# Last iteration of a graph and LSTM kernel: edge columns picked by matmul, residual added by TensorE

**Trace summary.** One profiled execution on the slowest core, in us unless ns is written; L12 is line 12 of the kernel. 1 busy time (PEld: TensorE's weight loads), 2 busy tenths in 40 slices (PEclk: granted clock), 3 DMA queues, 4 the chain that ended last, 5 costly groups with the idle time before them and its releaser, 6 DMA issues.

```text
span 525.0 us, 7579 instructions
## 1 busy us (share of the span) xinstructions
PE 461.2 (88%) x2512; PEld 396.9 (76%) x2512; DVE 374.7 (71%) x957; ACT 358.1 (68%) x729; POOL 92.0 (18%) x110
## 2 busy tenths in 40 slices
PE   8969999999999999998999978999879989822561
...
DVE  3485685667876878689869766798577788971536
ACT  3352599878668988568779874777898866850403
...
PEclk9999999999999999999999997999989988975767
...
GB/s 245 193 44 22 21 20 120 4 38 11 13 60 78 24 2 1 0 2 65 117 103 39 2 0 1 0 23 121 100 81 1 1 0 2 122 103 96 0 1 80
DMA packets 31642, 25.67 MB, mean 49 GB/s; under 512 B 2530, under 2 KB 27492, under 8 KB 31348
## 3 DMA queue, kind: packets, MB, share of 16 engines
...
## 4 chain that ended last, share of the span: by engine, by line
PE 64%; DVE 15%; ACT 9%; issue 4%; DMA 4%; POOL 3%; POOLq 0%; SPq 0%; DVEq 0%; ACTq 0%
PE ps L938 12%; PE ps L939 11%; PE ps L940 11%; PE ps L983 6%; PE ps L987 6%; PE ps L984 6%; ACT gates L550 4%; PE ps L1077 2%; DVE stats L807 2%; PE ps L1117 2%; DMA x_in<-x 1%; PE ps L1110 1%; PE ps L1125 1%; DVE res L930 1%; PE ps L1096 1%
## 5 line engine op out<-in xcount | busy, mean ns | idle before, releaser
L550 ACT ACTIVATE gates<-ps,lbias 128x256 f32<-128x256 f32 (+3 forms) x312 | 160.5, 569 | 34.2 <-PE ps L987 33.2
L514 POOL TENSOR_TENSOR rstd<-rstd,half_c 128x4 f32<-128x4 f32 x32 | 34.1, 1066 | 297.3 <-DVE rstd L813 297.3
L938 PE MATMUL ps<-h_t,wl_s 128*128 128x256 f32 (+3 forms) x240 | 81.4, 339 | 2.4 <-DVE h_t L864 1.5
L940 PE MATMUL ps<-h_t,wl_s 128*128 128x256 f32 (+3 forms) x240 | 79.7, 332 | 0.0
L939 PE MATMUL ps<-h_t,wl_s 128*128 128x256 f32 (+3 forms) x240 | 79.5, 331 | 0.0
L983 PE MATMUL ps<-rec,wl_s 128*128 128x256 f32 (+3 forms) x192 | 59.8, 317 | 4.0 <-ACT rec L640 3.1
L558 ACT ACTIVATE res<-res,shift,rstd 128x128 f32<-128x128 f32 x120 | 49.4, 484 | 16.2 <-POOL shift L519 15.9
L984 PE MATMUL ps<-rec,wl_s 128*128 128x256 f32 (+3 forms) x192 | 59.3, 315 | 0.0
L628 ACT ACTIVATE gates<-cell 128x512 f32<-128x512 f32 (+2 forms) x88 | 45.2, 525 | 16.7 <-DVE cell L762 14.6
L987 PE MATMUL ps<-rec,wl_s 128*128 128x256 f32 (+3 forms) x192 | 53.4, 319 | 3.1 <-DVE rec L800 3.1
L938 PEld LDWEIGHTS ps<-h_t,wl_s 128*128 128x128 f32 x240 | 45.7, 190 | 9.0 <-DVE h_t L864 2.1
(11 more groups left out here) (155 smaller groups left out, 1028.7 us busy)
## 6 DMA issues: line engine op xcount, KB each, us to landing
...
```

What stands on the lines that cost most here:

```text
L514: pool.tensor_tensor(r, r, half_c[:, 0:1].broadcast_to([128, G]), ALU.pow).then_inc(S[done], 1)
L550: act.activation(gates[:, s, g, 0:w], gate_bank(p, t, k, i, g)[:, 0:w], ACT.Tanh if g == GG else ACT.Sigmoid, bias=lbias[:, 0, p - 1, g:g ...
L938: mm(o, l[HI], r[HI], start=start, stop=False)
L940: return mm(o, l[LO], r[HI], start=False, stop=stop)
```

**Old kernel.**

- time, median of 3 (lowest, highest): 523.9 us (523.21, 525.56)
- profiled execution: its time, its span: 526.83 us, 525.0 us
- PE, PEld busy: 461.2 us (88%), 396.9 us (76%)
- DVE, ACT, POOL busy: 374.7 us (71%), 358.1 us (68%), 92.0 us (18%)
- mean granted clock: 0.945
- chain that ended last: PE 64%, DVE 15%, ACT 9%, issue 4%, DMA 4%, POOL 3%

**Computes.**

```python
h = relu(adj @ (x @ Wg0 + bg0)); h = relu(adj @ (h @ Wg1 + bg1))     # per batch entry
for p in 1..4:                                   # LSTM over windows of p tokens
    last = lstm_last(Wih[p-1], Whh[p-1], bih[p-1], bhh[p-1], windows(h, p))
    h[:, arange(512 // p) * p + p - 1] = last
x1 = layernorm(x + h)
Xq, Xv = x1 @ W_lin.T, x1 @ W_val.T              # 4 heads of 32
e = sum_d(leaky_relu(Xq[:, src] + Xq[:, dst], 0.2) * a) + log(adj[src, dst] + 1e-8)
attn = segment_softmax(e, src)                   # 256 edges (src, dst)
Y = segment_sum(attn * Xv[:, dst], src)          # the edges' nodes are 0..63
out = layernorm(x1 + Y @ W_out.T)
```

**Modification.** For iterations 0 to 2 the edge part stays. In iteration 3:

- PUT, G, GS and the transposes are gone. VectorE builds `pick` (job SG): for each chunk a 128 x 512 matrix, whose right half is 1 where the token is the edge's `dst` and whose left half is that plus 1 where it is `src`. x1 is split in two fp32r parts (XH on ScalarE; XL on GpSimd, for chunk 3 on VectorE in halves). TensorE multiplies them by `pick`, chunks 0 to 2 in jobs GM, chunk 3 in GX, into four banks.
- O starts with two matmuls of the identity with the two parts of x1. The statistics and the normalisation read the bank, and VectorE's addition into `res` is gone.

The set-up makes the edge ends of all partitions (`ends`), a rounded identity and the node numbers. The lists of all engines are new throughout, those of iterations 0 to 2 also.

```diff
@@ edge_ranks, edge_selections, edge_keys (set-up)
+                dve.wait_ge(S["ld_ident"], 32)
+                dve.tensor_copy(ident_r[:, :], ident[:, :])
+                    link(TS(spread_dst[:, k, :], C(C_ONES, C_ONES + 128), edge_f[:, 2 + k:3 + k], None, ALU.mult))
+                dve.tensor_copy(ends[:, :, :].rearrange("p n e -> p (n e)"), both)
@@ gpsimd
+                elif kind == "XL":
+                    c = int(at)
+                    pool.wait_ge(S["x1_high"], N["x1_high"][at, i])
+                    pool.tensor_tensor(x1_s[:, LO, c, :].rearrange("p (b d) -> p b d", b=G), res[:, :, c, :],
+                                       per_batch(x1_s[:, HI, c, :]).bitcast(f32), ALU.subtract)\
+                        .then_inc(S["x1_low"], 1)
@@ scalar
-                    ins = act.activation(res[:, b, k, :], res[:, b, k, :], ACT.Identity,
+                    ins = act.activation(res[:, b, k, :], (out_sum(k, i) if n else res[:, :, k, :])[:, b, :], ACT.Identity,
...
+                elif kind == "XH":
+                    c = int(at)
+                    if (at, i) in N["x1_norm"]:
+                        act.wait_ge(S["x1_norm"], N["x1_norm"][at, i])
+                        act.activation(per_batch(x1_s[:, HI, c, :]), res[:, :, c, :], ACT.Copy)\
+                            .then_inc(S["x1_high"], 1)
+                    else:
+                        for h in range(2):
+                            act.wait_ge(S["x1_done"], h + 1)
+                            act.activation(per_batch(x1_s[:, HI, c, :])[:, 2 * h:2 * h + 2, :],
+                                           res[:, 2 * h:2 * h + 2, c, :], ACT.Copy).then_inc(S["x1_high"], 1)
@@ vector
-                    statistics(1, int(at), "out_summed", "stats2", i)
+                    statistics(1, int(at), "out_full" if i == last else "out_summed", "stats2", i)
...
+                elif kind == "SG":
+                    c = int(at)
+                    dve.wait_ge(S["z_full"], max(N["z_full"][str(b), i] for b in (2, 3)))
+                    if c == 0:
+                        dve.wait_ge(S["ld_node"], 16)
+                    link(TS(pick[:, c, E:2 * E], ends[:, 1, :], node[:, c:c + 1], None, ALU.is_equal))
+                    dve.scalar_tensor_tensor(pick[:, c, 0:E], ends[:, 0, :], node[:, c:c + 1],
+                                             pick[:, c, E:2 * E].bitcast(f32), ALU.is_equal, ALU.add)\
+                        .then_inc(S["picked"], 1)
+                elif kind == "XL":
+                    for h in range(2):
+                        dve.wait_ge(S["x1_high"], N["x1_high"][at, i] - 1 + h)
+                        ins = TT(x1_s[:, LO, int(at), 2 * h * D:(2 * h + 2) * D].rearrange("p (b d) -> p b d", b=2),
+                                 res[:, 2 * h:2 * h + 2, int(at), :],
+                                 per_batch(x1_s[:, HI, int(at), :])[:, 2 * h:2 * h + 2, :].bitcast(f32), ALU.subtract)
+                        ins.then_inc(S["x1_rest"], 1)
@@ tensor
+            def pick_edges(c, b, i):
+
+                for hl in (HI, LO):
+                    ins = mm(bank(("GM", "0", i), b), x1_s[:, hl, c, b * D:(b + 1) * D], pick[:, c, :],
+                             start=(c == 0 and hl == HI), stop=(c == 3 and hl == LO))
+                return ins
...
-                    for c in range(EC):
-                        mm(bank(job, 0)[:, 0:E], spread[:, c, :], perm[:, c, :],
-                           start=(c == 0), stop=(c == EC - 1))
+                    for n, of in enumerate((spread, spread_dst)):
+                        for c in range(EC):
+                            mm(bank(job, 0)[:, n * E:(n + 1) * E], of[:, c, :], perm[:, c, :],
+                               start=(c == 0), stop=(c == EC - 1))
...
+                elif kind == "GM":
+                    c = int(at)
+                    pe.wait_ge(S["picked"], N["picked"][at, i])
+                    pe.wait_ge(S["x1_high"], N["x1_high"][at, i])
+                    pe.wait_ge(S["x1_low"], N["x1_low"][at, i])
+                    for b in range(G):
+                        pick_edges(c, b, i)
+                elif kind == "GX" and i == last:
+                    b = int(at)
+                    pe.wait_ge(S["picked"], N["picked"]["3", i])
+                    pe.wait_ge(S["x1_rest"], b // 2 + 1)
+                    pick_edges(3, b, i).then_inc(S["gx_full"], 1)
...
                 elif kind == "O":
                     c = int(at)
+                    if i == last:
+                        for hl in (HI, LO):
+                            mm(bank(job), ident_r[:, :], x1_s[:, hl, c, :], start=(hl == HI), stop=False)
                     pe.wait_ge(S["mw_ready"], 2 * i + 2)
```

The tail of TensorE's list, from the last LSTM groups on, before and after:

```diff
-    L431@6231 N2@7 L430@0546 N0@2 N3@3 GX3@1 GX1@7 GX2@5 GX0@0 Q1@4 Q0@6 V0@2 V1@3 SC@1 AB1@7 AB0@5 MW0@0 MW1@4 O2@2
-    O1@6 O0@3 O3@1
+    GM0@2145 L431@7306 L430@3706 GM1 N3@3 GM2 GX0 GX2 GX3 GX1 V1@7 Q1@0 Q0@6 V0@3 SC@2 AB0@4 AB1@5 MW1@1 MW0@7 O3@0
+    O1@3 O2@6 O0@2
```

More of the change, by code:

```diff
@@ L21 @@
 GATE_OF = {"i": GI, "g": GG, "f": GF, "o": GO}
-C_ID, C_MASK, C_NROW, C_IOTA, C_EDGE, C_ONES, C_EALL, C_END = (
-    0, 128, 192, 704, 960, 962, 1090, 1602)
+C_ID, C_MASK, C_NROW, C_IOTA, C_EDGE, C_ONES, C_EALL, C_NODE, C_END = (
+    0, 128, 192, 704, 960, 962, 1090, 1602, 1606)
 CHAINS = [(1, 0), (1, 1), (1, 2), (1, 3), (2, 0), (2, 1), (3, 1), (3, 0), (4, 0), (4, 1)]
@@ L82 @@
[L82 to L91, removed]
@@ L92 @@
-    GX3@3 Q0@5 V0@4 3: L300@620 L311@1745 2: V1@3 Q1@2 3: L310@0671 2: SC@4 3: L321@5320 L320@6713 2: AB1@5 AB0@4 3:
-    L400@271 L401@036 2: MW0@4 MW1@2 3: L410@5713 2: O1@0 3: L411@6427 2: O0@5 O2@1 O3@3 3: L421@0462 L420@7510 N1@4
-    L431@6231 N2@7 L430@0546 N0@2 N3@3 GX3@1 GX1@7 GX2@5 GX0@0 Q1@4 Q0@6 V0@2 V1@3 SC@1 AB1@7 AB0@5 MW0@0 MW1@4 O2@2
-    O1@6 O0@3 O3@1
+    U0@0 U1@1 W@23 Z1@4 U3@5 Y1@6 Z0@7 Z3@0 U2@1 Y3@2 Y0@3 Z2@4 H0@5 Y2@0 H1@7 H2@1 H3@3 P@6 1: U1@4 0: L100@205
+    L101@713 L102@206 L103@547 L200@320 E@65 L201@741 1: Z1@3 U3@2 U0@0 0: L210@7415 L211@6024 L301@713 1: Z0@5 0:
@@ new lines @@
+    LN@0 1: Y1@6 U2@2 0: L300@471 1: Z3@3 0: L311@0471 L310@5320 1: Y0@4 0: L321@7165 L320@3204 L400@716 L401@530 1:
+    Z2@2 Y3@4 0: N0@7 N2@1 N1@6 2: U1@5 0: L410@0327 L411@4310 1: Y2@2 2: U0@6 0: L420@7431 L421@0247 L430@3126 2:
+    Z0@0 0: L431@5473 1: H1@1 0: N3@2 1: H3@6 H0@5 H2@4 2: Z1@7 U2@3 1: L100@021 L102@654 L101@730 L103@215 0: GX1@6
+    GX2@7 GX0@3 GX3@4 1: L201@026 0: Q0@7 Q1@3 1: L200@145 0: V0@2 V1@6 2: U3@1 1: L210@4527 0: SC@6 1: L211@3015
+    L301@427 2: Y1@6 Y0@3 Z2@0 Z3@1 3: U0@5 0: AB0@2 AB1@4 2: Y2@7 3: U1@0 1: L300@246 0: MW1@7 1: L311@4652 0:
@@ new lines @@
+    MW0@0 1: L310@7163 L321@4520 L320@1763 2: Y3@4 0: O1@2 O3@5 1: L400@017 L401@632 0: O2@5 O0@0 3: Z0@1 Z1@3 U3@6
+    U2@7 1: L411@2504 L410@2650 N1@6 L421@7540 N2@3 N0@2 L420@1576 L431@4051 L430@3760 2: H0@4 H3@5 1: N3@1 2: H1@3
+    H2@7 3: Y0@6 Z2@2 2: L100@041 L102@537 L101@064 L103@137 L200@065 3: Y1@1 Z3@3 2: L201@476 1: GX0@5 GX3@4 GX2@7
+    GX1@6 2: L211@4072 L210@4506 L300@732 1: Q0@1 Q1@4 V1@5 3: Y3@0 2: L301@637 1: V0@2 SC@1 3: Y2@3 2: L311@4762
+    L310@5107 1: AB0@6 AB1@2 2: L320@4150 1: MW1@7 MW0@6 2: L321@2314 1: O1@5 O0@0 O3@6 O2@2 2: L400@731 L401@450
@@ new lines @@
+    L410@6237 L411@1405 L420@3726 L421@4105 N2@7 N0@3 L430@2641 L431@0576 3: H0@2 2: N1@3 N3@4 3: H1@1 H2@5 H3@0
+    L100@763 L102@412 L103@507 L101@631 L200@254 2: GX2@0 GX0@6 GX1@3 GX3@1 3: L201@756 2: V0@1 Q0@4 V1@3 Q1@7 SC@0
+    3: L210@6124 L211@3756 2: AB0@0 AB1@1 3: L301@243 L300@756 2: MW1@1 MW0@2 3: L311@0437 2: O0@6 3: L310@1524 2:
+    O1@3 O2@7 O3@0 3: L321@6152 L320@4370 L400@615 L401@243 N0@7 N2@1 L411@0264 L410@3750 N1@2 L421@6415 L420@3706
+    GM0@2145 L431@7306 L430@3706 GM1 N3@3 GM2 GX0 GX2 GX3 GX1 V1@7 Q1@0 Q0@6 V0@3 SC@2 AB0@4 AB1@5 MW1@1 MW0@7 O3@0
@@ L102 @@
[L102 to L126, removed]
@@ L127 @@
-    2: F0 F3 3: TC420 i431 g431 f431 o431 TC431 A1 g430 i430 f430 o430 TC430 A2 A0 GX3 GX1 GX2 GX0 Q1 Q0 V0 V1 SC
-    MW0 MW1 F2 F0 F1
+    CA0 CA1 X0 CA3 CA2 X1 W U0 X2 U1 X3 Z1 U3 LW Y1 Z3 Z0 U2 1: X0 X1 0: Y0 Z2 Y3 H0 Y2 H1 H2 H3 1: U1 0: i100 g100
+    o100 TC100 i101 o101 i102 g102 R100 o102 i103 TC102 o103 g103 R102 1: X3 0: TC103 g101 R103 TC101 i200 g200 R101
+    o200 i201 g201 o201 1: U3 2: X1 0: TC200 TC201 R200 1: U0 0: R201 1: X2 0: g210 i210 f210 1: Z1 0: o210 TC210
+    R210 g211 i211 f211 o211 TC211 i301 g301 R211 o301 TC301 LN R301 i300 g300 o300 1: U2 0: TC300 1: Z0 Z3 0: R300
@@ new lines @@
+    i311 g311 f311 o311 1: Y1 0: TC311 2: X0 0: i310 g310 f310 R311 o310 TC310 1: Y0 0: R310 i321 g321 f321 o321
+    TC321 i320 R321 f320 g320 o320 i400 g400 o400 i401 o401 TC400 TC320 g401 R320 1: Z2 Y3 0: TC401 2: X3 U1 0: g410
+    i410 f410 o410 TC410 i411 g411 f411 o411 TC411 A2 1: Y2 2: U0 X2 0: g420 i420 f420 A1 o420 TC420 A0 g421 i421
+    f421 o421 i430 TC421 g430 f430 o430 i431 g431 f431 TC430 o431 2: Z0 0: TC431 1: H1 H3 0: A3 1: H0 H2 2: Z1 U2 1:
```

(91 more changed lines are left out.)

51 lines of the change are left out of this document (13 added, 38 removed).

**Effect.** Faster: a run takes 2.9% less time than it did.

The changed kernel takes 508.0 us, median of four runs (507.45 to 511.3), against 523.8 us (523.21 to 525.56): the ratio is 0.971, 95% interval 0.966 to 0.975. The profiled execution took 508.39 us, its span is 506.4 us with a mean granted clock of 0.972 (before 0.945). The kernel before shows a slower state in some executions, which are left out wherever it is compared.

The account below looks back on a forecast made before the run. Most of the span was taken as TensorE-bound, but the change acts on the last iteration's serial chain. Savings of 11.4 + 2.5 + 0.7 less costs of 1.5 + 0.8 gave 12.3 us, so 511.6 us (506 to 516.5).

Parts of the forecast that it names:

- the new orders of the engines: All engines' job lists: taken as neutral within about 4 us; slower, about 527 us, if they cost the TensorE-bound middle some 4%.
- the last iteration's round trip through DRAM: Last normalisation of x1 to first projection: 16.1 us of store, gathers, addition, transposes and splits replaced, 11.4 us saved.
- the half-copy and the half-subtraction: New path after x1's last normalisation: half-copy on ScalarE, half-subtraction on VectorE, about 0.4 us each.
- the four subtractions of 0.7 us: New path just before the first projection: four subtractions at 0.68 to 0.7 us, projection starting near 475.8 us.
- The end: End of the kernel: four additions into res (2.6 us) leave VectorE, the chain there; 2.5 us saved.
- The clock: Last iteration's projections, at 0.43 us on the low clock: TensorE idles less before them, 0.7 us saved.
- The late matmuls: Beside the last LSTM steps: the other three chunks' 24 matmuls (6 to 10 us) must fit; 1.5 us charged.
- set-up and compares at 0.8 us: Extra set-up on busy TensorE and VectorE: wider sort matmuls, copies of the edge ends and compares cost 0.8 us.

**Why the prediction was right, and which terms were wrong.**

The forecast was 511.6 us (506 to 516.5); measured were 508.0 us. The time came out in the range. The mechanism, a serial stretch of the last iteration taken out, was right and so was its size as a whole. The kernel is 3.6 us faster than forecast, and the term that was off is the new orders of the engines, put at nothing. That some of the smaller terms agree is in part luck.

**The main cause: the last iteration's round trip through DRAM is gone.** With nothing beside it, the chain ran from the last normalisation of x1 through a store, gathers, an addition and transposes, 16.1 us to the first projection. Forecast to save 11.4 us there, it saved 11.6: 4.5 us are left. With the old path put back into the changed kernel, all lists else kept, the stretch was 15.9 us and the kernel took 520.3 us, 12.3 more (by the ratios to the kernel before, some 11). Inside the 4.5 us two readings of the forecast offset each other. It took the half-copy and the half-subtraction as 0.8 us in a row, where only the subtraction's 0.41 us shows behind the normalisation; and it had the four subtractions of 0.7 us follow one another without a wait, where they run 0.9 us apart, since each waits for its bank's matmuls (0.42 us each) and copy, but the projection starts behind the third.

**The end.** Taking the additions into `res` off VectorE was to save 2.5 us; the traces have the end 1.8 us shorter. Put back alone, the additions cost 2.5 us of the trace and the kernel took 511.1 us. So the term had about its size, though the ratios of that kernel (0.976) and of the changed one (0.971) have intervals that overlap. Some is given back, as the chain now ends with ScalarE's normalisations (4.1 us in one row), which wait for the second chunk's statistics.

**The clock.** 0.7 us were counted since TensorE would idle less before the projections and they would run at the high clock. They did go from 0.43 to 0.23 us each, and the stretch to the first scatter matmul is 0.6 us shorter. But the reason does not hold: with the old path on the new lists TensorE waited 16.2 us ahead of the transposes and the projections still ran at 0.23 us, with that stretch 0.45 us shorter; and with the new path behind the old lists up to the last LSTM they ran at 0.43. The size is luck; what sets the clock there stays open.

**The late matmuls.** 1.5 us were charged for 24 more matmuls beside the last LSTM; that stretch, up to the end of the last normalisation, is 1.3 us longer than before. This agreement too is in part luck, for the new lists shorten the same stretch: with the old path on them it is 96.2 us, before it was 98.1, and with the new path 99.45 us in each of three traces. So by the traces the matmuls and splits cost 3.2 us there, and the lists give 1.9 back.

**Not settled: set-up and compares at 0.8 us.** On the old lists, set-up and compares bring TensorE to the last LSTM 1.9 us later (374.8 and 374.9 us in two kernels, 373.0 in the one trace of before). On the new lists nothing of it is to be seen, and two executions of the changed kernel differ by 0.9 us at that mark.

**Wrong: "the new orders of all engines I take as neutral".** This is the term that failed. With the new path in both, the old lists bring TensorE to the last LSTM at 374.9 us and the new ones at 367.0; with the old path in both it is 373.0 and 368.4. In both pairs TensorE idles some 4 us less ahead of that mark on the new lists: 13.1 instead of 16.9 us with the new path, 12.9 instead of 17.2 with the old. That part is the lists'. The other 4 us of the first pair are busy time (353.9 instead of 358.0 us), and that is partly spread: the changed kernel's second trace has 355.3 us, and the old path on the new lists 355.5 against 355.8 before. By themselves, with the old path, the new lists give 3.5 us by the medians (4.7 by the ratio), at the edge of the 4 us that were allowed for them; with the new path in both they give 12 to 13 by the medians, 9 by the ratios. That the lists were wholly new was in the diff; a change of every engine's order has to have a size and not only a spread.

**And the two parts need each other, as far as the runs can tell.** The new path on the old lists took 521.1 us, 4.2 less than the kernel before beside it (6.2 by the ratio); the new lists with the old path took 520.3, 3.5 less (4.7 by the ratio); together 15.8 (15.4). So 8 us by the medians and 4.5 by the ratios come only with both, and the intervals of the three ratios together allow nearly nothing to 9 us. In the traces it is 8.7 us: 3.1 in the gap, 3.3 at the end and 3.3 ahead of the last LSTM, with 1.0 the other way in the rest. Only the gap's part has a mechanism that the traces show. On the old lists three chunks of x1 are normalised among the last gate groups, when VectorE is busy 28 of 30 us, and they can't be sooner, since `res` holds the iteration before until its own last norm is done. So their splits collide with the last chunk's normalisation (3.02 us instead of 1.11), and 18 of the 24 matmuls stand bare in the chain at 0.38 us each. The new lists finish the previous iteration's edge part sooner (its last output store is issued by 436 us, on the old lists by 460), and so the splits and picks are done when the last chunk comes. The part at the end goes with the clock: the first four scatter matmuls took 2.07 us in the one single-change kernel and 2.06 in the other, against 1.18 before and 1.22 in the changed kernel. Why it was low there was not tried, and with the new path behind the old lists up to the last LSTM it was 1.22 as well. The part ahead of the last LSTM is within what the same lists vary (366.9 to 368.4 us) together with the unsettled set-up.

The collision agrees with the Trainium skill, "SBUF — State Buffer", section "SBUF: two separate sides": VectorE and GpSimd share a port pair that is taken as an exclusive lock, and a one-operand VectorE operation in a two-port mode is among those that take it. The trace has the four parts at 0.34 us each undisturbed, and up to 1.31 us beside GpSimd's subtraction. Which of the two held the lock, and whether the normalisation ran in such a mode, the trace does not say.

That TensorE idles before it slows fits the Trainium skill, "TensorE: Matmul & The Clock Gate", Part 1, which has the array at 1.2 or 2.4 GHz by its recent activity: before the old transposes TensorE had waited 16.9 us, and they stand in a stretch with a granted clock of 0.50. But how soon it is fast again does not follow from the wait: the projections behind them ran at 0.43 us each in the kernel before, and at 0.23 behind the same transposes and a wait of 16.2 us in the kernel with the old path on the new lists.

**What stays open.** A kernel with the old lists up to the last LSTM and the new ones after it took 521.9 us, but 6.5 us of it are a wait at the seam, so it does not size the lists cleanly. Of the 7.9 us by which the new lists reach the last LSTM sooner, some 4 are idle time saved; how much of the rest is the order and how much luck with the clock was not separated. Nor was it tried what makes the clock low or high behind the gap and at the end, which goes with differences of 1 to 2 us in a stretch between executions.
